# Four places for the pieces of x in the head's second pass, the first four loaded during the middle stage

### What is the reference?

```
def L0(x):                                   # x: 8 x 64 x 128 x 128, float32
    h = concat(haar_dwt(x))                  # 4 bands at half resolution
    h = gelu(batchnorm(conv1x1(h, w_c1, b_c1)))
    o = conv1x1(gelu(conv1x1(layernorm(dwconv3x3(h)))))
    h = o + h
    h = gelu(batchnorm(conv1x1(h, w_c2, b_c2)))
    return haar_idwt(4 bands of h)           # back to full resolution
x = x + L0(_gn(x), ...)                      # the head makes this x
x = x + L1(_gn(x), ...)                      # four sweeps of line convolutions
```

### Which lines change?

`xc` gets four places instead of two and is allocated before the middle stage, in the part of the memory that the middle does not use. The middle's DMA queue loads pieces 0 to 3 after the sweep taps. In the head piece u uses place u % 4, and when VectorE has used piece u, the queue loads piece u+4. The stores, the two places of `x1` and all arithmetic are as they were.

```diff
+XROW = CHUNK * 4
+XAHEAD = 4
...
+            xc = first.enter_context(nc.sbuf_tensor("xc", [P, XAHEAD, XROW], F32, side="right"))
+            xc_in = [sem(f"xc_in{n}") for n in range(XAHEAD)]
...
         @block.sync          # middle
         def _(sp):
             sp.dma_start(sweep_taps[:, :, :], kern).then_inc(k_in, 16)
+            for u in range(XAHEAD):
+                k, p = u // PAIRS, u % PAIRS
+                sp.dma_start(xc[:, u, :], x[p * P:(p + 1) * P, k * XROW:(k + 1) * XROW]).then_inc(xc_in[u], 16)
             sp.wait_ge(k_in, 16)
...
         @block.sync          # head
         def _(sp):
-            def load(u, q):
-                k, p = u // PAIRS, u % PAIRS
+            def load(u):
+                k, p, q = u // PAIRS, u % PAIRS, u % XAHEAD
                 sp.dma_start(xc[:, q, :], x[p * P:(p + 1) * P, k * XROW:(k + 1) * XROW]).then_inc(xc_in[q], 16)
 
-            load(0, 0)
-            load(1, 1)
             for u in range(PIECES):
                 k, p = u // PAIRS, u % PAIRS
                 sp.wait_ge(part_ready, (u + 1) * TAPS)
-                if u + 2 < PIECES:
-                    load(u + 2, u % 2)
+                if u + XAHEAD < PIECES:
+                    load(u + XAHEAD)
...
-                dve.wait_ge(xc_in[q], 16 * (u // 2 + 1))
+                dve.wait_ge(xc_in[u % XAHEAD], 16 * (u // XAHEAD + 1))
```

More of the change, by code:

```diff
@@ L110, in sweep_block_kernel @@
             taps = whole.enter_context(nc.sbuf_tensor("taps", [P, SWEEPS * SHIFTS, P], F32, side="right"))
+            xc = first.enter_context(nc.sbuf_tensor("xc", [P, XAHEAD, XROW], F32, side="right"))
+            xc_in = [sem(f"xc_in{n}") for n in range(XAHEAD)]
             b_stats = first.enter_context(nc.sbuf_tensor("b_stats", [P, 2, BANDS // 2 * PAIRS * CHUNKS, BNF], F32,
                                                          side="right"))
-            middle(nc, sem, kern, z, z_stats, pw1q, parq, pw2, c2, b_stats, pcol, matrix, bank, taps)
-            head(nc, sem, x, x1s, z, c2, b_stats, pcol, matrix, bank, gn2_scale, gn2_bias)
+            middle(nc, sem, kern, z, z_stats, pw1q, parq, pw2, c2, b_stats, pcol, matrix, bank, taps, x, xc, xc_in)
+            head(nc, sem, x, x1s, xc, xc_in, z, c2, b_stats, pcol, matrix, bank, gn2_scale, gn2_bias)
         sweeps(nc, sem, x1s, out, taps, gn2_scale, gn2_bias, bank)
@@ L291, in _, with middle @@
                                          bias=zbias[:, q:q + 1]).then_inc(z_done, 1)
-def middle(nc, sem, kern, z, z_stats, pw1q, parq, pw2, c2, b_stats, pcol, matrix, bank, sweep_taps):
+def middle(nc, sem, kern, z, z_stats, pw1q, parq, pw2, c2, b_stats, pcol, matrix, bank, sweep_taps, x, xc, xc_in):
     QUAD = 4
@@ L598, in _, with head @@
                 last.then_inc(mid_ready, 1)
-def head(nc, sem, x, x1s, z, c2, b_stats, pcol, matrix, bank, gn2_scale, gn2_bias):
+def head(nc, sem, x, x1s, xc, xc_in, z, c2, b_stats, pcol, matrix, bank, gn2_scale, gn2_bias):
     PIECES = PAIRS * CHUNKS
-    XROW = CHUNK * 4
     XST = XROW // CHUNK
@@ L622, in head @@
         epst = sb("head_eps", [P, 1])
-        xc = sb("xc", [P, 2, XROW])
         g = sb("g", [P, 2, BANDS - 1, CHUNK])
@@ L642, in head @@
         pool_ready = sem("pool_ready")
-        xc_in = [sem(f"xc_in{n}") for n in range(2)]
         x1_out = [sem(f"x1_out{n}") for n in range(2)]
@@ L811, in _ @@
                 now, ov = piece_of(u)
-                xv = xc[:, q, :].rearrange("p (i a j b) -> p a b i j", a=2, j=W2, b=2)
+                xv = xc[:, u % XAHEAD, :].rearrange("p (i a j b) -> p a b i j", a=2, j=W2, b=2)
                 upper = [bank[q * 4 + 1], bank[q * 4]]
```

### Where does the old version spend its time?

The page is one execution under the profiler, slowest core; times in us unless marked ns, Lnnn a source line. Parts: engine busy times, 40 slices in busy tenths (PEclk is TensorE's granted clock), DMA queues, the critical chain, the costliest instruction groups (busy, mean ns, idle before and its releaser), DMA issues. The chain is left out here.

```text
span 3034.4 us, 63251 instructions
## 1 busy us (share of the span) xinstructions
PE 2769.5 (91%) x23794; PEld 2494.7 (82%) x23794; DVE 1696.5 (56%) x4907; ACT 633.2 (21%) x1429; POOL 314.0 (10%) x217
## 2 busy tenths in 40 slices
PE   5988975647999999999999996999999999999995
PEld 2454222217999999999999996999999999999995
DVE  6724777883444444466666664444444466666665
ACT  0142134546000555400000002300355500000000
POOL 0000037770000000000002220000000000002220
PEclk9998997878999999999999998999999999999998
DMA  6400029999900000000002998940000000000997
GB/s 263 194 20 2 1 78 268 258 255 266 93 0 0 0 0 0 0 0 0 0 0 28 123 111 172 189 42 0 0 0 0 0 0 0 0 0 0 103 126 102
DMA packets 898705, 204.39 MB, mean 67 GB/s; under 512 B 793568, under 2 KB 892000, under 8 KB 892384
## 3 DMA queue, kind: packets, MB, share of 16 engines
q1 hardware_dynamic: 898656, 203.73, 34.4%
HBM read 136.60 MB, written 67.11 MB: 67 GB/s over the span
## 5 line engine op out<-in xcount | busy, mean ns | idle before, releaser
L1030 PE MATMUL bank<-line,taps 128*128 128x128 f32 x20320 | 2273.5, 274 | 37.8 <-DVE line L1065 36.1
L1030 PEld LDWEIGHTS bank<-line,taps 128*128 128x128 f32 x20320 | 2272.7, 191 | 38.5 <-DVE line L1065 36.4
L1053 DVE SCALAR_TENSOR_TENSOR line<-bank,y 128x128 f32<-128x128 f32 x2032 | 675.7, 333 | 1060.4 <-PE bank L1030 1057.8
L1055 DVE SCALAR_TENSOR_TENSOR y<-bank,y 128x128 f32 (+1 forms) x1520 | 565.7, 372 | 0.0
L1010 ACT ACTIVATE y<-fresh 64x128 f32 (+1 forms) x1024 | 325.4, 318 | 708.8 <-DVE fresh L1055 702.8
L904 POOL TENSOR_TENSOR y<-y,res 128x1024 f32<-128x1024 f32 x48 | 113.7, 2413 | 2155.8 <-DVE y L1055 2050.7
L706 PE MATMUL bank<-z,c 128*128 128x512 f32 x256 | 149.5, 740 | 99.1 <-DVE x L832 96.3
L999 ACT ACTIVATE y<-y,gn_bias,gn_scale x128 | 93.7, 802 | 615.8 <-DMA y<-x_rows 613.6
L706 PEld LDWEIGHTS bank<-z,c 128*128 128x128 f32 x256 | 58.1, 239 | 189.7 <-DVE x L832 121.4
L1055 DVE SCALAR_TENSOR_TENSOR fresh<-bank,y 128x128 f32<-128x128 f32 x512 | 143.7, 281 | 0.0
L273 PE MATMUL bank<-xb,scaled 128*128 128x512 f32 x256 | 121.6, 636 | 0.0
(11 more groups left out here) (121 smaller groups left out, 574.2 us busy)
## 6 DMA issues: line engine op xcount, KB each, us to landing
xb<-in_x SPq DMA_DIRECT2D x16, 2048.0 KB, 17.0
xc<-in_x SPq DMA_DIRECT2D x32, 1024.0 KB, 9.9
x_rows<-x SPq DMA_DIRECT2D x64, 512.0 KB, 7.7
y<-x_rows SPq DMA_DIRECT2D x32, 1024.0 KB, 11.6
res<-x_rows SPq DMA_DIRECT2D x128, 256.0 KB, 6.4
out<-y SPq DMA_DIRECT2D x48, 512.0 KB, 10.9
out<-y SPq DMA_DIRECT2D x32, 160.0 KB, 3.9
out<-y SPq DMA_DIRECT2D x16, 128.0 KB, 2.7
```

Of the source, the lines that this page charges most:

```text
L1030: last = nc.tensor.matmul(sums(c, sweep, parity), taps[:, sweep * SHIFTS + d, :], line[:, c, :, d:d + W2], start=(d == 0), stop=(d == SHIF ...
L1053: nc.vector.scalar_tensor_tensor(out=inner(line, c), in0=sums(c, sweep, parity), scalar=0.0, in1=src, op0=ALU.max, op1=ALU.add).then_inc(l ...
L1055: nc.vector.scalar_tensor_tensor(out=dst, in0=sums(c, sweep, parity), scalar=0.0, in1=src, op0=ALU.max, op1=ALU.add).then_inc(y_ready[c], 1)
```

### What were the times without the change?

| what | value |
|---|---|
| time, median of 3 | 3035.5 us (3033.86 to 3037.05) |
| profiled execution: time, span | 3036.23 us, 3034.4 us |
| TensorE busy | 2769.5 us (91%) |
| VectorE busy | 1696.5 us (56%) |
| ScalarE busy | 633.2 us (21%) |
| GpSimd busy | 314.0 us (10%) |
| DMA, mean | 67 GB/s, 204.39 MB |

### What happened to the run time?

Faster: a run takes 0.61% less time than it did.

The changed kernel takes 3017.71 us (median of 4 runs, 3017.32 to 3019.13) against 3036.28 us (3033.86 to 3039.59) for the kernel before beside it: ratio 0.9939, 95% interval 0.9922 to 0.9956, that is 18.6 us or 0.6% less. In the later experiments the kernel before took 3033.17 us (median of 13 runs) and 3033.97 us (of 7), so the gain is 15 to 19 us by the runs it is set against. The profiled execution took 3017.99 us with a span of 3016.2 us.

A forecast was written before the change was run, and what follows sets the result against it. The prediction took the DMA engines to bound the head's second pass at 14.9 us a pair, above VectorE's 13.2. From 3034 us, 17 us over the pairs and 5 us from middle-stage loads, together 22, gave 3013 us, range 2994 to 3027.

The forecast's parts named there:

- the wait on x would nearly vanish: Head's second pass: with four places a load has one pair more time, 13 to 16 us, nearly ending 43.6 us of waits.
- the DMA engines would be the new limit and show as VectorE waiting for the stores: Head's second pass: 14.9 us of transfer a pair exceeds VectorE's 13.2 us, so VectorE waits for stores freeing x1's two places.
- a pair would come down to its 14.9 us of transfer, worth 17 us in all: Head's second pass: 0.93 of 16.0 us is transfer, so 1.1 us less a pair over about 15 pairs, 17 us.
- the pieces loaded in the middle stage would give 5 us more: Start of the head's second pass: early loads take two loads of 2.7 us out of the full stretch, 5 us more.
- 385 GB/s at a full share: Full DMA rate inferred from the head's preparation, 131 GB/s at a share of 0.34, giving 2.7 us a load.
- The way of not getting faster: Head's second pass: DMA queue already saturated, earlier loads only delay stores, about 3034 us; chance 0.09 within 0.2%.

### Why was the prediction right, and where a term was off?

Main cause: with two places, a load was issued one pair ahead and behind the stores of the pair before, so VectorE waited 43.6 us for x on every second piece; with four places it is issued two pairs ahead and that wait is gone. Only 18.6 us of it became time, because the bytes of a pair (2.1 MB in, 2.1 MB out) fill the DMA engines: a pair went from 15.99 to 15.14 us at a DMA share of 0.96, and VectorE now waits 28.3 us for the stores that free its two places for finished pieces (`x1`). With a third such place added and only the bytes of each later load halved, the number of DMAs unchanged, all of these waits vanish and the time is 2990.29 us; with the third place and whole loads it is 3013.67 us.

- That the wait on x would nearly vanish: it did, from 43.6 us to none.
- That the DMA engines would be the new limit and show as VectorE waiting for the stores: they did, 28.3 us in 14 waits. That it is the transfers and not the count of places is shown by the third place: the wait only moved back to x (16.4 us), a pair over pieces 14 to 30 took 14.98 us against 15.02 us with two places, and the time fell by about 4 us. The places are a second limit, hidden below the first: with no loads after the first four, two places still left 9.3 us of waits (3000.94 us) and three left none (2990.51 us). That it is the transfers and not the number of DMAs that SyncE issues is shown by the halved loads, beside which the unchanged stores of a pair were issued in 7.33 us instead of 12.22. The Trainium skill, page "DMA: Bandwidth & Descriptors", section "Issuing engines are not separate DMA queues", says that DMAs from all engines run on the same 16 DMA engines, and that issuing from several only saves the sequencer's time, usually small beside the transfer. The trace agrees in so far as the shortest issues of a pair, four stores of 595 ns and two loads of 327 ns, sum to 3.0 us beside 14.5 us of transfer; in the traffic they took some 14 us of the 15.14, and no run here issued from a second engine.
- That a pair would come down to its 14.9 us of transfer, worth 17 us in all: this term was too large. The engines did become the limit, and a pair's transfer measured 14.5 us, but the share reached 0.96 and not 1.0, so a pair took 15.14 us; and the steady stretch has 13 pairs, not 15. It gave 11.1 us. The 16.0 us a pair of before was read off windows whose length of 32 us was chosen; the starts of the pieces bear it out with 15.99 us.
- That the pieces loaded in the middle stage would give 5 us more: this step had the place wrong, and no run shows its size to be more than luck. It also reckoned with 385 GB/s at a full share, where loads alone measured 421. The first four pieces did shorten by 5.2 us, from 33.15 to 27.99, but with the same four loads at the start of the head they take 28.80 us and the kernel 3017.86 us, as the loads fit into the idle DMA time of the preparation; with two places and two loads in the middle stage they take 32.49 us and the kernel 3034.97 us, the time of before. Some 4.4 of the 5.2 us thus come from the four places, wherever their first loads stand; in the changed kernel the wait before piece 4 went from 7.57 us for x to 3.23 us for the stores.
- Not forecast: the head began 2.3 us earlier in the profile of the changed kernel. This is not put down to the change: with the four loads at the start of the head it began at 429.29 us, as before (429.36 us), and that kernel's span was still 17.2 us shorter; with two places and two loads in the middle stage it began at 425.70 us, and the time was that of before.
- The way of not getting faster (the queue saturated already, stores that come later costing what the loads gain, about 3034 us) was half true: two thirds of the old wait, 28.3 of 43.6 us, came back at the stores. It fell short because a pair with two places kept the engines busy for 14.9 of its 15.99 us, and with four places a pair is only 0.6 us longer than its transfer.

### What carries over to other kernels?

When an engine waits for a load, count first how much of the stage the DMA engines are busy: share times length of a round is an estimate of the length that a deeper prefetch can reach, here 14.9 us forecast and 15.1 measured. After that the wait moves to another buffer, and one more place there gave 4 us in all but no faster round; fewer bytes shortened it (13.11 us a pair with halved loads), and longer runs in the stores are left to try, which no run here did. A load that is needed at the start of a stage need not be pulled into the stage before when the preparation already hides it, as it did here to within 0.8 us.

### What did the runs show of the hardware?

- The same DMA share can mean two things. With two places of x the engines were at 0.93 and VectorE lost 43.6 us; with three places of x1 and halved loads they were at 0.92 and it lost nothing. So the share alone does not tell whether an engine waits. Nor is 1.0 its top: the row loads at the start of the sweeps show 1.10 (below).
- Stores in runs of 512 bytes cost about twice what loads in runs of 8 KB cost. In the middle stage the four loads (with the end of the load of the sweep taps, in runs of 10 KB) moved 421 GB/s at a share of 1.01; the stores alone, in the kernel with three places of `x1` and no loads after the first four, moved 165 GB/s at 0.76, by an estimate 217 GB/s at a share of 1. By these two rates the 2.1 MB in and 2.1 MB out of a pair need 5.0 and 9.7 us, together about the 14.5 us that the share gives. The loads of the sweeps, in runs of 1 KB, moved 348 GB/s at 1.10, so shorter runs cost loads too. Windows of the changed kernel, in the middle stage and at the start of the sweeps:

```profile
176.00:186.00 10.00, 6.21 (x126) 3.02 (x131) 1.12 (x6) 9.25 (x5) 0.00 (x0) 0.55 1.01 421
...
684.00:705.00 21.00, 18.54 (x150) 18.55 (x151) 7.21 (x30) 20.41 (x29) 0.00 (x0) 0.85 1.10 348
```

  The Trainium skill, page "DMA: Bandwidth & Descriptors", section "Specifications", gives 512 bytes as the smallest transfer that runs at line rate. These stores are at that size and reached about half the rate of the long loads, and the measurement decides; whether the runs alone do it, or the direction too, no run here separates.
- The length of a DMA's issue on SyncE does not follow the DMA share. A store's issue took 595 to 601 ns at the least in every kernel. Its median was 1146 ns at a share of 0.93 (before), 2138 ns at 0.96 (after) and 2482 ns at 0.97 (a third place of `x1`), but 1658 ns at 0.76 (that, with no loads after the first four) and 860 ns at 0.92 (that, with halved loads). The stores are the same in all five, so the part above the least is not a matter of their own size; what sets it was not tried.

```profile
L685 SPq DMA_DIRECT2D x_rows<-x x64: 596/1146/5907, 444.5 to 685.8; - x64
L687 SPq DMA_DIRECT2D x_rows<-x x64: 595/2138/6602, 441.4 to 667.3; - x64
L688 SPq DMA_DIRECT2D x_rows<-x x64: 601/2482/6137, 440.6 to 661.4; - x64
L686 SPq DMA_DIRECT2D x_rows<-x x64: 595/1658/3023, 441.4 to 638.1; - x64
L689 SPq DMA_DIRECT2D x_rows<-x x64: 595/860/5089, 443.9 to 640.3; - x64
```

- TensorE's mean granted clock between 250 and 300 us, in the middle stage, was 0.73 in three kernels (before, with the loads at the head's start, and with the halved loads) and 0.83 in the other five, which started piece 0 between 425.7 and 427.1 us instead of 428.8 to 429.4. The clock was at its lower level, 0.50 (1.2 GHz), from 260 to 285 us in the kernel before and from 260 to 275 us in the changed one (0.50 to 0.51 in stretches of 5 us), after TensorE had stood mostly idle (busy 0.87 us and 0.48 us from 255 to 260 us). The halved loads have loads in the middle stage and yet the longer low stretch, so it does not come from them; which of the two a run gets was not tried and stays open.
